# Scores five tiles ahead instead of four, a fourth place for turned probabilities, and context loads spread one per tile

**Profile.** The page is one execution under the profiler, slowest core; times in us unless marked ns, Lnnn a source line. Parts: engine busy times, 40 slices in busy tenths (PEclk is TensorE's granted clock), DMA queues, the critical chain, the costliest instruction groups (busy, mean ns, idle before and its releaser), DMA issues.

```text
span 705.9 us, 16919 instructions; the slowest of 8 cores (692.0 to 705.9 us)
## 1 busy us (share of the span) xinstructions
PE 648.4 (92%) x6787; PEld 488.7 (69%) x6787; DVE 455.9 (65%) x893; ACT 477.5 (68%) x642; POOL 506.4 (72%) x336
## 2 busy tenths in 40 slices
PE   5899999899999999999997799999999778599977
PEld 4457776677677787786765577877776758477877
DVE  5777666466656656556787456555678658689843
ACT  3797777577777557757875577577678677545541
POOL 6589888788797788997896689699877232358700
PEclk9999999999999999999999999999999899679988
DMA  8689999999999999999999999999998943600000
GB/s 243 173 187 186 239 189 201 223 198 249 204 231 225 209 197 220 229 227 224 203 220 178 233 226 237 195 263 231 194 234 198 184 126 74 201 16 2 2 1 4
DMA packets 370349, 128.43 MB, mean 182 GB/s; under 512 B 354416, under 2 KB 360672, under 8 KB 369888
## 3 DMA queue, kind: packets, MB, share of 16 engines
q1 hardware_dynamic: 358176, 105.59, 80.6%
q10 hardware_dynamic: 12096, 21.77, 12.3%
HBM read 36.82 MB, written 0.11 MB: 52 GB/s over the span
## 4 chain that ended last, share of the span: by engine, by line
PE 53%; DMA 15%; DVE 11%; POOL 8%; issue 7%; ACT 4%; SPq 1%; ACTq 0%; POOLq 0%; DVEq 0%
PE ps L733 16%; PE ps L592 6%; PE ps L594 6%; PE ps L593 6%; DMA W<-W 4%; DMA W<-third_probabilities 4%; DVE tile_score_maxima L1426 3%; DMA W<-work 3%; PE ps L940 3%; DMA W<-x_rows 3%; POOL work L548 3%; PE ps L979 2%; POOL W L548 2%; POOL third_probabilities L548 2%; PE ps L918 2%
## 5 line engine op out<-in xcount | busy, mean ns | idle before, releaser
L1426 DVE TENSOR_REDUCE tile_score_maxima<-ps 128x1 f32<-128x1500 f32 x112 | 192.5, 1719 | 145.8 <-PE ps L594 145.8
L733 PE MATMUL ps<-context_rows,W 128*128 128x128 bf16 (+1 forms) x2688 | 254.7, 222 | 14.5 <-DMA W<-x_rows 7.4
L733 PEld LDWEIGHTS ps<-context_rows,W 128*128 128x128 bf16 (+1 forms) x2688 | 213.3, 97 | 23.6 <-issue 13.2
L733 PE MATMUL ps<-context_rows_low,W 128*128 128x128 bf16 x1344 | 167.9, 220 | 0.0
L1091 ACT ACTIVATE work<-ps,minus_maxima 128x1500 f32<-128x1500 f32 x75 | 113.3, 1510 | 67.5 <-DVE minus_maxima L1433 67.5
L548 POOL TENSOR_TENSOR third_probabilities<-third_probabilities 128x1500 bf16<-128x1500 f32 x37 | 112.4, 3037 | 36.4 <-ACT third_probabilities L1101 31.1
L548 POOL TENSOR_TENSOR work<-work 128x1500 bf16<-128x1500 f32 x38 | 116.2, 3057 | 31.0 <-ACT work L1101 21.9
L733 PEld LDWEIGHTS ps<-context_rows_low,W 128*128 128x128 bf16 x1344 | 131.6, 98 | 5.8 <-issue 1.4
L548 POOL TENSOR_TENSOR W<-work,x_rows 128x1500 bf16<-128x1500 f32 x37 | 112.7, 3046 | 26.0 <-ACT x_rows L1101 18.4
L592 PE MATMUL ps<-context_T,queries_outputs 128*128 128x500 bf16 x336 | 128.7, 383 | 1.8 <-DVE rcol L1486 1.6
L594 PE MATMUL ps<-context_T,queries_outputs 128*128 128x500 bf16 x336 | 128.5, 382 | 0.0
(11 more groups left out here) (286 smaller groups left out, 964.4 us busy)
## 6 DMA issues: line engine op xcount, KB each, us to landing
context_rows<-in_ctx_rows ACTq DMA_DIRECT2D x42, 256.0 KB, 5.0
context_T<-in_ctx_T ACTq DMA_DIRECT2D x42, 250.0 KB, 4.4
W<-in_W SPq DMA_DIRECT2D x3, 768.0 KB, 4.8
M_N_split<-in_V SPq DMA_DIRECT2D x1, 2048.0 KB, 7.7
context_rows<-in_ctx_rows SPq DMA_DIRECT2D x6, 256.0 KB, 8.4
context_T<-in_ctx_T SPq DMA_DIRECT2D x6, 250.0 KB, 7.5
queries_outputs<-M_N_split SPq DMA_DIRECT2D x32, 46.9 KB, 2.1
W<-in_W SPq DMA_DIRECT2D x5, 256.0 KB, 4.8
```

The source lines that it names most:

```text
L733: last = pe.matmul(outputs_of(tau), v[0:n, a, c, :], cx_part(b % 2, low, slice(C * c, C * (c + 1)))[0:n], start=a + c + low == 0, stop=a = ...
L1426: dve.tensor_reduce(m_raw[:, tau % 4:tau % 4 + 1], scores_of(tau), mybir.AxisListType.XY, ALU.max, negate=True).then_inc(sem("m_raw"), 1)
```

**Starting point.**

| what | value |
|---|---|
| time, median of 3 runs | 707.74 us (706.4 to 710.42) |
| the profiled execution's own time | 708.01 us |
| span of its slowest core, core 6 (cores: 692.0 to 705.9) | 705.9 us |
| PE busy | 648.4 us (92%) |
| DVE, ACT, POOL busy | 455.9, 477.5, 506.4 us |
| chain that ended last | PE 53%, DMA 15%, DVE 11%, POOL 8%, issue 7%, ACT 4% |
| DMA queue q1 (transposes and the sync queue's loads) | 105.59 MB, 80.6% of 16 engines' span |
| DMA queue q10 (loads of ACT) | 21.77 MB, 12.3% |

**Computes.**

```python
x = x + jnp.tanh(g_xattn[0]) * _L0_xattn_ref(_layernorm(x, axis=-1), ctx_1024, ctx_1024, ...)
def _L0_xattn_ref(Q, K, V, Wq, bq, Wk, bk, Wv, bv, Wo, bo):
    ...
    scores = jnp.einsum('bhqd,bhkd->bhqk', q, k) * scale
    attn = jax.nn.softmax(scores, axis=-1)
    out = jnp.einsum('bhqk,bhkd->bhqd', attn, v)
    ...
    return out @ Wo + bo
```

**Change tried.** LEAD goes from 4 to 5: scores of tile g+5 stand before the outputs of tile g, and the loops of all engines shift by one tile against the outputs. Turned probabilities get a fourth place (TURNS), and their semaphores count modulo four; the three places of float probabilities and of their bf16 rows stay. The loads of the transposed context move from tiles -1, 0, 1 of a batch to 1, 2, 3, those of the plain context from 4, 5, 6 to 5, 6, 7. CT_LOW and CX_LOW, the steps g at which GpSimd makes the context's low parts, keep their numbers. Some semaphores are merged to free room.

```diff
-LEAD = 4
+LEAD = 5
 RING = 3
+TURNS = 4
...
-CT_LOAD, CX_LOAD = (-1, 0, 1), (4, 5, 6)
+CT_LOAD, CX_LOAD = (1, 2, 3), (5, 6, 7)
 CT_LOW, CX_LOW = (-1, 0, 1), (3, 4, 5)
...
+        fourth = sb("fourth_turned", [P, 2 * HALF_ROW])
...
-                  (W1_flat[:, 2048:2048 + 2 * HALF_ROW], W2_flat[:, 0:2 * HALF_ROW], W2_flat[:, 2 * HALF_ROW:4 * HALF_ROW])]
+                  (W1_flat[:, 2048:2048 + 2 * HALF_ROW], W2_flat[:, 0:2 * HALF_ROW], W2_flat[:, 2 * HALF_ROW:4 * HALF_ROW], fourth[:, :])]
...
-                if tau >= RING:
-                    sp.wait_ge(sem("pv_mm"), tau - RING + 1)
-                sp.dma_start_transpose(turned[tau % RING][:, 0], prob_rows[tau % RING][0]).then_inc(sem(f"turned_hi{tau % RING}"), 16)
+                if tau >= TURNS:
+                    sp.wait_ge(sem("pv_mm"), tau - TURNS + 1)
+                sp.dma_start_transpose(turned[tau % TURNS][:, 0], prob_rows[tau % RING][0]).then_inc(sem(f"turned_hi{tau % TURNS}"), 16)
...
                     if tau >= RING:
-                        pool.wait_ge(sem(f"turned_lo{tau % RING}"), 16 * (tau // RING))
+                        pool.wait_ge(sem(f"turned_lo{(tau - RING) % TURNS}"), 16 * ((tau - RING) // TURNS + 1))
...
-                v = turned[tau % RING]
+                v = turned[tau % TURNS]
...
                 if tau >= RING:
-                    act.wait_ge(sem(f"turned_hi{tau % RING}"), 16 * (tau // RING))
+                    act.wait_ge(sem(f"turned_hi{(tau - RING) % TURNS}"), 16 * ((tau - RING) // TURNS + 1))
```

More of the change, by code:

```diff
@@ L397, in _ @@
                 sp.wait_ge(sem("p_hi"), tau + 1)
-                if tau >= RING:
-                    sp.wait_ge(sem("pv_mm"), tau - RING + 1)
-                sp.dma_start_transpose(turned[tau % RING][:, 0], prob_rows[tau % RING][0]).then_inc(sem(f"turned_hi{tau % RING}"), 16)
+                if tau >= TURNS:
+                    sp.wait_ge(sem("pv_mm"), tau - TURNS + 1)
+                sp.dma_start_transpose(turned[tau % TURNS][:, 0], prob_rows[tau % RING][0]).then_inc(sem(f"turned_hi{tau % TURNS}"), 16)
                 sp.wait_ge(sem("p_lo"), tau + 1)
-                sp.dma_start_transpose(turned[tau % RING][:, 1], prob_rows[tau % RING][1]).then_inc(sem(f"turned_lo{tau % RING}"), 16)
+                sp.dma_start_transpose(turned[tau % TURNS][:, 1], prob_rows[tau % RING][1]).then_inc(sem(f"turned_lo{tau % TURNS}"), 16)
                 if tau == W_AT:
@@ L430, in _ @@
                 sp.wait_ge(sem(f"key_rows{k}"), 16 * len(STACK) * (STEPS1 // KEY_SEMS))
-            sp.dma_start(V1, V1_d).then_inc(sem("ld_V1"), 16)
-            sp.dma_start(V2, V2_d).then_inc(sem("ld_V2"), 16)
+            sp.dma_start(V1, V1_d).then_inc(sem("ld_V"), 16)
+            sp.dma_start(V2, V2_d).then_inc(sem("ld_V"), 16)
             sp.wait_ge(sem("x_own"), 3)
@@ L726, in outputs @@
                     pe.wait_ge(sem(name), k + ahead)
-                v = turned[tau % RING]
+                v = turned[tau % TURNS]
                 for a, ready in enumerate(("turned_hi", "turned_lo")):
-                    pe.wait_ge(sem(f"{ready}{tau % RING}"), 16 * (tau // RING + 1))
+                    pe.wait_ge(sem(f"{ready}{tau % TURNS}"), 16 * (tau // TURNS + 1))
                     for c in range(KC):
@@ L875, in spread_gates @@
             def spread_gates(L):
-                pe.wait_ge(sem(f"g{L}"), 1)
+                pe.wait_ge(sem("token_gates"), L + 1)
                 for e in range(E):
@@ L881, in spread_gates @@
                     if e % 4 == 3:
-                        last.then_inc(sem(f"gb{L}"), 1)
+                        last.then_inc(sem("gates_spread"), 1)
             up0(0)
@@ L1011, in _ @@
             pe.matmul(bank(0)[0:OWN, 0:E], xn_own, small[:, WR:WR + E], start=True, stop=True).then_inc(sem("lg"), 1)
-            pe.wait_ge(sem("ld_V1"), 16)
-            pe.wait_ge(sem("ld_V2"), 16)
+            pe.wait_ge(sem("ld_V"), 32)
             def up1(e):
@@ L1267, in _ @@
                 if e in (4, 5):
-                    act.wait_ge(sem("gb1"), e - 3)
+                    act.wait_ge(sem("gates_spread"), 2 + e - 3)
                     act.activation(y_e[:, 4 * (e - 4):4 * (e - 3), :].rearrange("p e n -> p (e n)"), bank(6 + e - 4, 4 * OWN), ACT.Copy
@@ L1553, in _ @@
             link(dve.tensor_tensor(sel, sel, eq, ALU.add))
-            dve.tensor_tensor(sel, sel, sig_own, ALU.mult).then_inc(sem("g0"), 1)
+            dve.tensor_tensor(sel, sel, sig_own, ALU.mult).then_inc(sem("token_gates"), 1)
             xo = hid[:, 1, 0:OWN]
@@ L1559, in _ @@
             for h in range(2):
-                dve.wait_ge(sem("gb0"), h + 1)
+                dve.wait_ge(sem("gates_spread"), h + 1)
                 y = y_e[:, 4 * h:4 * h + 4, :].rearrange("p e n -> p (e n)")
@@ L1669, in _ @@
             dve.wait_ge(sem("rw_T"), 1)
-            dve.tensor_copy(tmp[0:E, 0:OWN], bank(0)[0:E, 0:OWN]).then_inc(sem("g1"), 1)
+            dve.tensor_copy(tmp[0:E, 0:OWN], bank(0)[0:E, 0:OWN]).then_inc(sem("token_gates"), 1)
             def weighted(h):
```

**Outcome.** Run time went up by 2.2%.

The changed kernel took 722.97 us (median of 4 runs, 720.8 to 727.07), the kernel before beside it 707.74 (median of 3): a ratio of 1.0216, with a 95% interval from 1.0139 to 1.0293. So the change costs 2.2%, some 15 us.

The account below looks back on a forecast made before the run. The prediction took TensorE to set the pace in the 112 tiles. From 707.7 us it took off a gain of 15 and added 20 of waits for late low pieces: about 713 us, range 697 to 724.

Parts of the forecast that it names:

- TensorE sets the pace: In the 112 tiles TensorE bounds the kernel: busy all 50 us from 440 on, 43.85 of 50 from 340 on.
- a low piece that comes late is paid in full: At 15 batch changes TensorE waits for the context's third low piece, cannot recover it: 19 to 20 us lost.
- GpSimd starts as soon as its input is there: GpSimd's low part in the tile traced: no earlier start possible, context piece done at 309.0, TensorE waits 1.9 us.
- The gain of 13 to 16 us: Whole gain forecast on TensorE: transpose waits removed, a drain gain, and a little from spread loads; 13 to 16 us.
- the waits for transposes: Output products' waits for late transposes, about 13 us with the two smaller; nearly all should go with one more tile's lead.
- a shorter drain: At the end, the last score product finishes one output product earlier, about 2 us, which the drain gains.
- The strongest way to the other side: GpSimd early enough at most batch changes, whole gain of 15 stands: 693 us; chance of faster by over 0.5%: 0.25.

**Why the prediction was right in its direction and wrong in its size.**

**TensorE sets the pace, and a low piece that comes late is paid in full: right.** The prediction said that the last low piece of each batch's transposed context, left at its step while the scores moved one tile ahead, comes after TensorE wants it: 1.9 us late, 1.3 where a query product stands ahead of the batch's first scores in TensorE's order, nothing where a projection does (both are other matmuls, which give GpSimd time), 19 to 20 us in all. This is the main cause of the measured outcome. Measured were 20.7 us a core, 21.1 on the slowest. On the slowest core the piece is ready 9.22 to 9.28 us after the start of the row maxima two tiles earlier (forecast 9.3) at eleven of fifteen changes of batch. Of these, TensorE waited 1.2 us where a query product lies between, 1.4 to 1.74 where little or nothing does, 0.6 behind a product of weights, and not at all at the three with a projection. Moving GpSimd's low parts one step earlier in the changed kernel took the wait away and the ratio to the kernel before from 1.0216 to 0.9961; moving them one step later in the kernel before made 16.7 us of it and a ratio of 1.019.

**GpSimd starts as soon as its input is there: right at eleven changes of batch, wrong at four.** At those the piece came after 9.98 to 11.08 us, with waits of TensorE from 2.2 to 3.1 us, and GpSimd was itself behind. The trace of the changed kernel, core 2, shows it at one of them:

```profile
417.95 3.04 POOL L550 TENSOR_TENSOR W<-work,x_rows 128x1500 bf16<-128x1500 f32 x1 [1.39 <-DMA W<-W]
...
430.09 3.02 POOL L550 TENSOR_TENSOR W<-work,x_rows 128x1500 bf16<-128x1500 f32 x1
...
433.08 1.01 POOL L507 TENSOR_TENSOR context_T_low<-context_T 128x500 bf16<-128x500 f32 x1
...
434.15 0.39 PE L594 MATMUL ps<-context_T,queries_outputs 128*128 128x500 bf16 x1 [3.14 <-POOL context_T_low L507]
```

The low part at 417.95 waited 1.39 us for a transpose to leave the place of its rows. From there to the end of the context piece at 434.09 GpSimd alternated low parts of 3.0 us and context pieces of 1.0, and never stood idle for over 0.15 us. So a late transpose can reach TensorE through GpSimd and the scores. At the four changes the waits are some 5 us longer in all than they were elsewhere behind the same products; without these the twelve waits would come to about 16 us, an estimate from the same trace. That the forecast of 19 to 20 met 21.1 is thus in part luck.

**The gain of 13 to 16 us: this is the step that failed, it was mis-sized.** It came from the waits for transposes, 13.2 us on core 6 of the kernel before, and 2 us of a shorter drain. The waits did go, but core 6 was the slowest core largely because it had most of them: with the 1.0 us at the first tile the eight cores had 3.2 to 14.5 us, 8.2 on average, and the change took off 7.0. Nor does the drain gain: TensorE's idle time in it was only 4.3 us and is 3.6 now, while at the start, where one more tile of scores stands ahead of the first output product, it rose from 1.6 to 3.1. With the late piece mended, where the whole gain had to show, the kernel was 0.4% faster than before, 2.7 us; with lead 4 and the loads spread alone it was 0.3% faster, an interval that reaches 1; with the late piece mended and the loads left as they were, so that lead and fourth place stand alone, it was 0.5% slower. Besides, one trace was taken for the rule: on the other chip the mean of the cores of the kernel before was 694.5 us over 23 runs, against 697.6 in that trace, so a part of its waits may be of that execution or that chip. The forecast was 713 us, 5 over before; measured were 723, some 15 over.

**Why a longer lead earns so little here.** Turned probabilities got a fourth place, but the bf16 rows that the transposes read kept three. The timeline of the kernel before, core 6, shows one late transpose:

```profile
400.44 4.59 SPq L400 DMA_TRANSPOSE W<-third_probabilities  x1
...
404.82 1.45 ACT L1101 ACTIVATE x_rows<-work 128x1500 bf16<-128x1500 f32 x1 [3.38 <-DMA W<-x_rows]
404.87 0.22 PE L733 MATMUL ps<-context_rows,W 128*128 128x128 bf16 x1 [2.60 <-DMA W<-x_rows]
...
406.74 3.03 POOL L548 TENSOR_TENSOR W<-work,x_rows 128x1500 bf16<-128x1500 f32 x1 [3.35 <-DMA W<-W]
```

The output product waits 2.60 us, ScalarE 3.38 and GpSimd 3.35, all for the transposes. The lead gives slack to the first of the three alone. That this is why the lead gains nothing is argued from these lines; a fourth place for the rows was not tried.

**The strongest way to the other side,** that other waits of TensorE fall into the same tiles and the gain of 15 stands, did not come: where only the low parts of the kernel before were moved, absorbed were at most 3.7 us of 16.7, and 2.0 by the mean of the cores on one chip.

The sum of what was measured per core in the changed kernel: +20.7 at changes of batch, +1.5 in other scores and query products (mostly the start), -7.0 at output products, -1.8 elsewhere, +2.1 busy, together 15.5 (the loop grew by 15.4, the terms are rounded). So what was to be a gain of 15 came to 5.2 in these traces, and the forecast of 20 - 15 = 5 to 15.

**What to carry to other kernels.**

When a pipeline's lead grows, every side job whose place is counted from the other end of the pipeline moves against its consumer: list each producer's place in both counts, and compare its path (here 9.2 us from the scores that start it) with the time until it is wanted (7.5 where nothing lies between), before looking at any engine's load. An engine that idles can still be late, if its job stands behind one with a long path. And size a gain by the mean of the cores and over several executions, not by the slowest core of one, whose waits are partly why it is the slowest: 13.2 us of waits there, and 2.7 us to be won.

**What the runs showed of the hardware.**

TensorE's clock fell to half for a short stretch after four of the new stalls of core 2. The changed kernel around the first of them (start and end, length, busy time of PE, PEld, DVE, ACT and POOL, then the granted clock, the DMA share and GB/s):

```profile
60.00:63.00 3.00, 0.56 (x3) 0.06 (x1) 0.00 (x0) 1.78 (x3) 3.00 (x2) 1.00 1.06 238
63.00:66.40 3.40, 2.93 (x17) 2.15 (x18) 1.46 (x1) 0.38 (x1) 3.40 (x2) 0.54 0.53 121
66.40:69.00 2.60, 2.60 (x31) 2.01 (x30) 1.29 (x5) 1.96 (x3) 0.01 (x1) 0.95 0.00 0
```

TensorE was busy for 0.56 us of 3 while it waited 2.91 us for GpSimd; then the granted clock was 0.54 in this stretch, nearly all of it at the lower level of 1.2 GHz, and 0.95 in the next. The first score matmul behind the wait took 0.60 us where it takes 0.38 otherwise. It happened behind the waits of 2.9, 2.2, 2.5 and 3.1 us, and behind none of the waits up to 1.74 on that core; one of 2.68 in the drain had no fall behind it. The length of the wait alone does not decide: over the eight cores, up to 540 us, 16 of the 28 waits of 2.2 to 3.1 us had such a fall behind them, on core 5 none of three. The lost clock, added up over the tiles, is 4.3 us a core in the changed kernel, 3.0 before, and 1.3 in the kernel with the low parts one step earlier; the difference of 1.3 can be a part of the 2.1 us of busy time.
The Trainium skill, page "TensorE: Matmul & The Clock Gate", Part 1, says that the idle array is gated to 1.2 GHz and activity releases it to 2.4; the trace agrees, with 0.54 behind the wait and 0.95 after it.
